# Transposes before the attention fold, down pieces at other blocks, and another order of the product items

## The chip, the cores and the metric

The program runs on eight cores of one Trainium2 chip, each core on its own batch element, with no exchange between them. The time is that of the slowest core in device microseconds. Each core has TensorE (PE; its weight loads are shown as PEld), VectorE (DVE), ScalarE (ACT), GpSimd (POOL) and the queue of SyncE (SP), which issues DMAs. Engines run their own instruction lists and meet only at semaphores.

## The reference

```python
x = x + attn(layernorm(x))      # x: (8, 512, 256), chunked linear attention with decay
x = x + ffn(layernorm(x))
# attn: out + alpha * (reads @ W_read.T); reads from keys shifted by one step,
#       values out @ W_write.T, weights exp(diffs * log(sigmoid(decay))), causal
# ffn:
q = (h @ Wq.T), sim = q . keys ; top 8 of 128 keys twice, top 8 of their 64 sums -> indices (of 4096)
w = silu(h . down[indices]) * softmax(scores)
experts = sum_k w_k * up[indices_k]
mlp = silu(h @ Wg.T) * (h @ Wu.T) @ Wd.T
return mlp + experts
```

## The kernel before

A core holds 512 tokens of 256 features. Attention is dense: `W_write` and `W_read` are folded into one matrix `wc` (`fold_attention`, L374, two halves of its output), xhat is transposed by TensorE (`transposed`, L392) and copied to `xT` by VectorE in two halves, then come scores (`scores`, L409), values v from `xT` and `wc`, and reads. ScalarE copies `wc` out of PSUM (L636), then loads two function tables, computes log gamma and the decay table (L641); GpSimd masks that table (L1316) and VectorE multiplies scores by it (`masked`, L912).

The experts are dense too. For all 4096 experts z = down · x is computed in 32 blocks of 128 (`z(i)`, L512; `silu_of(i)`, L731), in float32 accuracy by three float16 products of a high and a low part. The down table is split into parts in eight pieces of four blocks: `emb_hi(m)` on ScalarE (two copies, L717 and L719), `emb_lo(m)` on GpSimd (L1322). z(4m) waits for emb_lo(m). The up table has eight pieces too, `up_hi_piece` on ScalarE and `up_lo_piece` on VectorE. `table_squares` sums squares for the scales.

The chosen experts' weights are brought into the dense form by one-hot matmuls: `build(n)` on VectorE (L1096) compares the index table with counters (L1114, L1119, L1123), SyncE moves the rows by DMA (L349), and `scatter(n)` on TensorE (L541) fills PSUM for eight of the 128 token positions of each of four tiles. There are 16 scatters, four to a chunk of 128 tokens. For the first six, `keep_late(n)` on ScalarE (L735) copies the second half of the experts out of PSUM.

A product item (`ITEMS`) is one quarter of a chunk over a range of blocks: `product(k)` on VectorE (L1126) multiplies scattered weights by silu(z), `g_hi(k)` on ScalarE (L742) and `g_lo(k)` on VectorE (L1155) split it, `up_proj` on TensorE (L561) multiplies by the up table. Chunk 0's quarters are cut in three ranges of blocks, chunk 1's first two in two; the rest are whole. `g_ready` (L301) says which items a part of `up_proj` waits for.

Every order is written out by hand. Tuples name the block after which a step stands: `DOWN_PIECE_AFTER` (L261) for down pieces 2 to 7, `UP_SQUARES_AFTER` (L262), `KEEP_AFTER` (L263), `UP_PIECE_AFTER` (L255), `SCATTER_AFTER` (L256), `TABLES_AFTER` (L253) for the index table, `THIRD_AFTER` (L258). scatter(0) and (1) stand behind z(15), scatter(2) behind z(17). z(i) reuses the PSUM bank of z(i−3) and waits for its silu. VectorE's list is written line by line (L1172 to L1305).

Of the kernel before, what the change touches and what calls it, by code (L numbers as in the profile page):

```python
# [20 lines left out]
NI = NE // P  # L21
# [15 lines left out]
NDOWN = NPIECE // 2  # L37
# [14 lines left out]
def dense_kernel(nc, x, wwrite, wreadT, scalars, wq, keys, down, up, wg, wu, wd,  # L52
                 ident_d, diffs_d, causal_d, iota_d, rank_d, out):
    ctx = ExitStack()
    with ctx:
# [202 lines left out]
        THIRD_AFTER = 28  # L258
        EXP_AFTER = 6
        H_AFTER = (1, 2)  # L260
        DOWN_PIECE_AFTER = (3, 5, 8, 15, 20, 22)  # L261
        UP_SQUARES_AFTER = (10, 15)  # L262
        KEEP_AFTER = (16, 17, 19, 19, 21, 23)  # L263


# [1 line left out]
        EARLY = 6  # L267
        ITEMS = [(n // 4, n % 4, range(0, NI // 2)) for n in range(EARLY)]
        ITEMS += [(0, n, range(NI // 2, 3 * NI // 4)) for n in range(4)]
        ITEMS += [(1, n, range(0, NI)) for n in (2, 3)]  # L270
        ITEMS += [(0, n, range(3 * NI // 4, NI)) for n in range(4)]
        ITEMS += [(1, n, range(NI // 2, NI)) for n in (0, 1)]

        THIRD, WHOLE, LAST_CUT, ALL_WHOLE = EARLY, EARLY + 4, EARLY + 6, len(ITEMS)
        ITEMS += [(c, e, range(0, NI)) for c in range(2, NCHUNK) for e in range(4)]

# [13 lines left out]

        def before(k):

            return k - 1 if k == ALL_WHOLE else k - 4

        def g_low_done(engine, k):

# [59 lines left out]
        def _(pe):  # L358
# [38 lines left out]
                        last = pe.transpose(dst[:, at:at + P], src[:, q, kc * P:(kc + 1) * P], ident)  # L397
                last.then_inc(sem(done), 1)

            fold_attention(0)  # L400
            pe.wait_ge(sem("ident_in"), 16)
            pe.wait_ge(sem("xhat_first"), 1)
            transposed(bank(0), xhat, 0, "t1_full")
            pe.wait_ge(sem("xhat_second"), 1)
            transposed(bank(1), xhat, 1, "t1_full")
            fold_attention(1)


            def scores(s, first, end):  # L409
# [8 lines left out]
            pe.wait_ge(sem("xT"), 1)  # L418
            scores(0, 0, T // 2)
            scores(1, P, T // 2)  # L420
            pe.wait_ge(sem("xT"), 2)
            scores(0, T // 2, T)
            scores(1, T // 2, T)
# [180 lines left out]
        def _(act):  # L604
            def copy(dst, src, scale=1.0):
                return act.activation(dst, src, ACT.Copy, scale=scale)  # L606
# [133 lines left out]
                copy(p_late[n], bank(4 + 2 * (n % 2), 2).rearrange("p (t i) -> p i t", i=NI)[:, NI // 2:]).then_inc(sem("p_late"), 1)  # L740

            def g_hi(k):  # L742
                act.wait_ge(sem("g32"), k + 1)

                if k == 0:
                    act.wait_ge(sem("z_full"), NI // 2)
                if k == 4:
                    act.wait_ge(sem("z_full"), 3 * NI // 4)
                if k == WHOLE:
                    act.wait_ge(sem("z_full"), NI)  # L750
                if ITEMS[k][0] >= 2:
                    act.wait_ge(sem("up"), ITEMS[k][0] - 1)
                copy(g_part(0, k), g_full(k)).then_inc(sem("g_hi"), 1)
# [20 lines left out]
            for i in range(NI):  # L774
                if i == BLOCKS_RAW:

                    act.wait_ge(sem("h_lo"), NIC)
                if i == BLOCKS_MLP:

                    act.wait_ge(sem("down_full"), 2)  # L780
                silu_of(i)
                if i == TABLES_AFTER:
                    act.wait_ge(sem("tab_full"), 1)
                    copy(tab16[:, 0:2], bank(TABLE_BANK)[:, 0:2 * P].rearrange("p (n t) -> p n t", n=2)).then_inc(sem("tab_ij"), 1)
                    copy(tab16[:, 2], bank(TABLE_BANK)[:, 2 * P:3 * P], P_SCALE).then_inc(sem("tab_hi"), 1)
                if i in H_AFTER:
                    h_hi(NIC - 2 + H_AFTER.index(i))
                if i in DOWN_PIECE_AFTER:
                    emb_hi(2 + DOWN_PIECE_AFTER.index(i))
                if i == EXP_AFTER:  # L790
                    act.wait_ge(sem("esub"), 1)
                    act.activation(esub, esub, ACT.Exp).then_inc(sem("exped"), 1)
                    load_table(ACT.Silu, 4)
                for n, at in enumerate(UP_SQUARES_AFTER):
                    if i == at:
                        table_squares(4 + n)
                for m, at in enumerate(UP_PIECE_AFTER):
                    if i == at:
                        up_hi_piece(m)
                for n, at in enumerate(KEEP_AFTER):  # L800
                    if i == at:
                        keep_late(n)
                        g_hi(n)
                if i == THIRD_AFTER:
                    for k in range(THIRD, WHOLE):
                        g_hi(k)

            for k in range(WHOLE, len(ITEMS)):
                g_hi(k)


# [1 line left out]
        def _(dve):  # L813
# [312 lines left out]
            def product(k):  # L1126

                c, e, blocks = ITEMS[k]
                n = 4 * c + e
                here = slice(blocks[0], blocks[-1] + 1)  # L1130
                from_psum = blocks[0] == 0
                if from_psum:
                    dve.wait_ge(sem("p_full"), n + 1)
                else:
                    dve.wait_ge(sem("p_late"), n + 1)
                if k == 0:
                    dve.wait_ge(sem("z_out"), NI // 2)
                if k == THIRD:
                    dve.wait_ge(sem("z_out"), 3 * NI // 4)
                if k == WHOLE:  # L1140
                    dve.wait_ge(sem("z_out"), NI)
                    dve.wait_ge(sem("emb_lo"), NDOWN)
                if before(k) >= 0:
                    dve.wait_ge(sem("g_hi"), before(k) + 1)
                    g_low_done(dve, before(k))
                t0 = (c * CHUNK + e * QUARTER) * NQ
                probs = (bank(4 + 2 * (n % 2), 2).rearrange("p (t i) -> p i t", i=NI)[:, here] if from_psum else
                         p_late[n][:, blocks[0] - NI // 2:blocks[-1] + 1 - NI // 2])
                dve.scalar_tensor_tensor(g_full(k), probs, col(PROB), silu_z[:, here, t0:t0 + QUARTER * NQ],  # L1149
                                         ALU.mult, ALU.mult).then_inc(sem("g32"), 1)  # L1150
                if from_psum:
                    dve.wait_ge(sem("g32"), k + 1)
                    dve.sem_inc(sem("p_used"), 1)

            def g_lo(k):  # L1155
# [110 lines left out]
            product(10)
            product(11)
            up_lo_piece(6)
            up_lo_piece(7)
            product(12)  # L1270
            product(13)
            g_lo(10)
            g_lo(11)
            g_lo(12)
            product(14)
            g_lo(13)
            product(15)
            g_lo(14)
            product(16)
            g_lo(15)  # L1280
            product(17)
            g_lo(16)
            g_lo(17)
            product(18)
# [23 lines left out]
        @block.gpsimd  # L1308
        def _(pool):
            pool.wait_ge(sem("xhat_first"), 1)  # L1310
            pool.wait_ge(sem("xhat_second"), 1)
            pool.tensor_tensor(xin, xin, xhat, ALU.add).then_inc(sem("xsum"), 1)

            pool.wait_ge(sem("causal_in"), 16)
            pool.wait_ge(sem("decay_exp"), 1)
            pool.tensor_tensor(decay_tab[:, 0:P], decay_tab[:, 0:P], causal, ALU.mult).then_inc(sem("decay_tab"), 1)  # L1316
            kf_hi, gate_hi, up_hi, down_hi = weight_parts(0)
            kf_lo, gate_lo, up_lo, down_lo = weight_parts(1)
            pool.wait_ge(sem("down_hi"), 1)
            pool.tensor_tensor(down_lo, raw_wd, down_hi, ALU.subtract).then_inc(sem("down_lo"), 1)  # L1320

            def emb_lo(m):  # L1322
                pool.wait_ge(sem("emb_hi"), m + 1)
                pool.tensor_tensor(parts[:, m, 1], scaled[:, m % NSCALED], parts[:, m, 0], ALU.subtract).then_inc(sem("emb_lo"), 1)  # L1324

            def h_lo(c):
                pool.wait_ge(sem("h_hi"), c + 1)
                pool.tensor_tensor(h_s[:, 1, c], h32[:, c % 3], h_s[:, 0, c], ALU.subtract).then_inc(sem("h_lo"), 1)

            def zero_rows(n):  # L1330
                pool.wait_ge(sem("sim_full") if n == 0 else sem("topped"), 8 if n == 0 else 2)
# [71 lines left out]
```

## Time and profile before

| | us |
|---|---|
| median of 3 runs | 191.71 (191.56 to 192.5) |
| profiled execution | 193.07 |
| its slowest core (5), first to last instruction | 191.3 |
| its cores' spans | 187.9 to 191.3 |
| busy on core 5: PE, DVE, ACT, POOL | 169.6, 147.8, 122.2, 37.6 |
| chain that ended last, by engine | PE 45%, DVE 27%, ACT 11%, issue 7%, DMA 6% |

The profile shows one execution. A line of the timeline has start, duration, engine, source line, operation, the tiles written and read, the count, and in brackets the idle time of the engine just before it with what released it. The granted clock is TensorE's, 1.00 being 2.4 GHz and 0.50 being 1.2 GHz; it has no other level.

### The profile page before, as it was taken

Reading aid. Unit: us, or ns where it says so; the run is one execution under the profiler, and the core shown is the slowest. Engines: PE = TensorE matmul, PEld = TensorE weight load, DVE = VectorE, ACT = ScalarE, POOL = GpSimd, SP = SyncE. Lnnn points to the kernel's source line nnn. Section 1 sums busy time; section 2 is a strip of 40 time slices with the busy share of each in tenths; the row PEclk is TensorE's granted clock in tenths of the full one; section 3 lists DMA queues with packets and bytes.
Section 4 is the critical chain, followed back from the end, with each engine's and each line's share of the span. In section 5 each row is a group of like instructions: output and inputs, shape, how many; then the busy total and the mean of one; then the engine's idle time right before and its main releaser. Section 6 shows DMA issues by size and latency. Waiting matters only on the chain.

```text
span 191.3 us, 3313 instructions; the slowest of 8 cores (187.9 to 191.3 us)
## 1 busy us (share of the span) xinstructions
PE 169.6 (89%) x1208; PEld 115.8 (61%) x1208; DVE 147.8 (77%) x383; ACT 122.2 (64%) x170; POOL 37.6 (20%) x25
## 2 busy tenths in 40 slices
PE   7089998889999999999599999798895999599994
PEld 2078875544444444843266775453795999599883
DVE  1532689688999999999976999899799899977101
ACT  3057959689999999979758668999624422332000
POOL 0040000000199998008040005310000000000000
PEclk9859999999999999999969999999999999999999
DMA  5799998019930021000220040100100020300000
GB/s 118 208 332 334 348 341 305 16 46 315 356 163 2 7 55 48 3 0 0 57 58 0 6 108 0 43 13 22 36 0 0 3 55 5 84 27 3 27 3 27
DMA packets 6209, 17.11 MB, mean 89 GB/s; under 512 B 1584, under 2 KB 2992, under 8 KB 4784
## 3 DMA queue, kind: packets, MB, share of 16 engines
q1 hardware_dynamic: 5760, 16.10, 26.5%
q10 hardware_dynamic: 432, 0.79, 1.6%
q8 instruction: 10, 0.16, 0.3%
q14 instruction: 7, 0.06, 0.1%
HBM read 13.73 MB, written 0.52 MB: 75 GB/s over the span
## 4 chain that ended last, share of the span: by engine, by line
PE 45%; DVE 27%; ACT 11%; issue 7%; DMA 6%; SPq 1%; ACTq 0%; DVEq 0%; POOL 0%; POOLq 0%
PE psum L364 20%; PE psum L570 11%; PE psum L467 5%; ACT embs L606 5%; DMA zone<-in_wreadT 5%; PE psum L556 4%; DVE late L1149 3%; DVE scaled L1149 3%; ACT zone L733 3%; DVE small L861 2%; DVE embs L308 2%; PE psum L378 2%; DVE small L1114 2%; PE psum L397 1%; DMA one_hot<-small 1%
## 5 line engine op out<-in xcount | busy, mean ns | idle before, releaser
L364 PE MATMUL psum<-small,embs 128*128 128x512 f16 x192 | 45.4, 387 | 2.6 <-ACT zone L733 1.7
L570 PE MATMUL psum<-embs 128*128 128x256 f16 x320 | 41.4, 272 | 2.1 <-ACT embs L606 2.1
L570 PEld LDWEIGHTS psum<-embs 128*128 128x128 f16 x320 | 30.9, 98 | 5.7 <-ACT embs L606 2.2
L364 PEld LDWEIGHTS psum<-small,embs 128*128 128x128 f16 x192 | 18.4, 100 | 24.9 <-ACT zone L733 4.4
L733 ACT ACTIVATE zone<-psum,small 128x512 f32<-128x512 f32 x32 | 21.3, 688 | 8.9 <-PE psum L364 8.9
L1324 POOL TENSOR_TENSOR embs<-scaled,embs 128x1024 f16<-128x1024 f32 x8 | 18.1, 2274 | 38.0 <-ACT embs L606 28.9
L606 ACT ACTIVATE embs<-scaled 128x1024 f16<-128x1024 f32 x14 | 14.8, 1060 | 13.2 <-DVE scaled L1149 12.9
L606 ACT ACTIVATE embs<-late 128x512 f16<-128x512 f32 (+2 forms) x20 | 12.3, 629 | 14.6 <-DVE late L1149 13.7
L364 PE MATMUL psum<-small,late 128*128 128x512 f16 x96 | 20.9, 379 | 0.0
L556 PE MATMUL psum<-one_hot 128*128 128x128 f16 x256 | 18.0, 223 | 2.2 <-DMA one_hot<-small 2.1
L556 PEld LDWEIGHTS psum<-one_hot 128*128 128x128 f16 x256 | 16.9, 114 | 4.1 <-DMA one_hot<-small 2.6
L364 PEld LDWEIGHTS psum<-small,late 128*128 128x128 f16 x96 | 9.3, 98 | 11.4 <-DVE zone L1041 0.3
L308 DVE TENSOR_TENSOR embs<-late,embs 128x512 f16<-128x512 f32 (+2 forms) x20 | 13.5, 689 | 1.1
L570 PE MATMUL psum<-scaled,embs 128*128 128x256 f16 x64 | 11.1, 273 | 3.3 <-ACT embs L606 1.9
L1149 DVE SCALAR_TENSOR_TENSOR late<-psum,small,zone 128x512 f32<-128x512 f32 (+1 forms) x10 | 9.6, 962 | 3.5 <-PE psum L556 3.0
L467 PE MATMUL psum<-one_hot,small 128*128 128x512 f16 x48 | 10.9, 380 | 1.3 <-DVE small L826 0.7
L606 ACT ACTIVATE scaled<-embs,small 128x1024 f32<-128x1024 f32 (+1 forms) x10 | 11.4, 1148 | 0.0
L364 PE MATMUL psum<-zone 128*128 128x256 f16 x96 | 10.8, 273 | 0.0
L1169 DVE SCALAR_TENSOR_TENSOR late<-psum,small,late 128x256 f32<-128x256 f32 x4 | 1.9, 482 | 11.4 <-PE psum L570 11.4
L364 PEld LDWEIGHTS psum<-zone 128*128 128x128 f16 x96 | 9.4, 98 | 1.5
L1320 POOL TENSOR_TENSOR zone<-zone 128x2048 f16<-128x2048 f32 x1 | 4.1, 4092 | 31.4 <-ACT zone L606 31.4
L1149 DVE SCALAR_TENSOR_TENSOR scaled<-psum,small,zone 128x1024 f32<-128x1024 f32 x6 | 7.7, 1282 | 2.9 <-PE psum L556 1.8
(148 smaller groups left out, 273.4 us busy)
## 6 DMA issues: line engine op xcount, KB each, us to landing
embs<-in_down SPq DMA_DIRECT2D x4, 1024.0 KB, 20.7
embs<-in_up SPq DMA_DIRECT2D x4, 1024.0 KB, 11.3
one_hot<-small SPq DMA_DIRECT2D x32, 64.0 KB, 2.0
zone<-in_wg SPq DMA_DIRECT2D x1, 1024.0 KB, 10.3
zone<-in_wu SPq DMA_DIRECT2D x1, 1024.0 KB, 12.6
zone<-in_wd SPq DMA_DIRECT2D x1, 1024.0 KB, 14.7
zone<-in_wq SPq DMA_DIRECT2D x1, 512.0 KB, 9.8
late<-small SPq DMA_DIRECT2D x16, 32.0 KB, 1.9
```

The source lines that it names most:

```text
L308: return engine.tensor_tensor(g_part(1, k), g_full(k), g_part(0, k), ALU.subtract)
L364: last = pe.matmul(dst, stat(s, k), mov(m, k), start=(n == 0), stop=(n == 3 * ks - 1))
L378: last = pe.matmul(bank(2)[:, ec * D:(ec + 1) * D], ww_sb[:, k, ec * P:(ec + 1) * P], wr_sb[:, k, :], start=(k == 0), stop=(k == KC - 1))
L467: last = pe.matmul(bank(PAIR[q] + n), x2s[:, s, k].rearrange("p (t q) -> p q t", q=NQ)[:, q], kf_s[:, m, k, n * 512:(n + 1) * 512], start= ...
L556: last = pe.matmul(bank(4 + 2 * (n % 2) + t // 4)[:, (t % 4) * P:(t % 4 + 1) * P], b_rows(n // 2 % 2, g), a_rows(n // 2 % 2, part, g), sta ...
L570: last = pe.matmul(bank(UP_BANK[c % 2])[:, 0:D], g_s[:, c % 2, m, i, :], up_w(w, i), start=(i == 0 and (m, w) == HALVES[0]), stop=(i == NI ...
L606: return act.activation(dst, src, ACT.Copy, scale=scale)
L733: act.activation(silu_z[:, i], z_bank(i), ACT.Silu, scale=col(Z_IN0 if i < 2 * BLOCKS else Z_IN)).then_inc(sem("z_out"), 1)
L861: dve.tensor_reduce(col(n), v, AX_X, ALU.max, apply_absolute_value=True).then_inc(sem(done), 1)
L1149: dve.scalar_tensor_tensor(g_full(k), probs, col(PROB), silu_z[:, here, t0:t0 + QUARTER * NQ], ALU.mult, ALU.mult).then_inc(sem("g32"), 1)
L1320: pool.tensor_tensor(down_lo, raw_wd, down_hi, ALU.subtract).then_inc(sem("down_lo"), 1)
L1324: pool.tensor_tensor(parts[:, m, 1], scaled[:, m % NSCALED], parts[:, m, 0], ALU.subtract).then_inc(sem("emb_lo"), 1)
```

## The change

At the start of TensorE's list, both halves of the fold move behind the first half scores of tiles 0 and 1; the transposes come first. On ScalarE the down pieces 4, 5, 6 and 7 stand behind blocks 11, 15, 15 and 18 instead of 8, 15, 20 and 22, the second squares of the up table behind block 13 instead of 15, and the copies of the index table ahead of silu(10) instead of behind it. GpSimd's last down piece waits for the second low up piece. The items of chunk 0's last quarter of blocks (four, over 8 blocks each) are numbered ahead of chunk 1's two whole quarters; VectorE still multiplies the two whole ones first (`PRODUCTS`), but splits chunk 0's four before them, and ScalarE takes g_hi in the order of the numbers.

```diff
-        DOWN_PIECE_AFTER = (3, 5, 8, 15, 20, 22)
-        UP_SQUARES_AFTER = (10, 15)
+        DOWN_PIECE_AFTER = (3, 5, 11, 15, 15, 18)
+        UP_SQUARES_AFTER = (10, 13)
...
         ITEMS += [(0, n, range(NI // 2, 3 * NI // 4)) for n in range(4)]
+        ITEMS += [(0, n, range(3 * NI // 4, NI)) for n in range(4)]
         ITEMS += [(1, n, range(0, NI)) for n in (2, 3)]
-        ITEMS += [(0, n, range(3 * NI // 4, NI)) for n in range(4)]
         ITEMS += [(1, n, range(NI // 2, NI)) for n in (0, 1)]
-        THIRD, WHOLE, LAST_CUT, ALL_WHOLE = EARLY, EARLY + 4, EARLY + 6, len(ITEMS)
+        THIRD, LAST_CUT, WHOLE, ALL_WHOLE = EARLY, EARLY + 4, EARLY + 8, len(ITEMS)
+        PRODUCTS = [k for k in range(len(ITEMS)) if k < LAST_CUT] + [WHOLE, WHOLE + 1]
         ITEMS += [(c, e, range(0, NI)) for c in range(2, NCHUNK) for e in range(4)]
+        PRODUCTS += [k for k in range(LAST_CUT, len(ITEMS)) if k not in PRODUCTS]
+        def multiplied(engine, k):
+            engine.wait_ge(sem("g32"), PRODUCTS.index(k) + 1)
...
-            return k - 1 if k == ALL_WHOLE else k - 4
+            return -1 if k in (WHOLE, WHOLE + 1) else k - 1 if k == ALL_WHOLE else k - 4
...
-            fold_attention(0)
             pe.wait_ge(sem("ident_in"), 16)
             pe.wait_ge(sem("xhat_first"), 1)
             transposed(bank(0), xhat, 0, "t1_full")
             pe.wait_ge(sem("xhat_second"), 1)
             transposed(bank(1), xhat, 1, "t1_full")
-            fold_attention(1)
...
             scores(0, 0, T // 2)
             scores(1, P, T // 2)
+            fold_attention(0)
+            fold_attention(1)
             pe.wait_ge(sem("xT"), 2)
...
-                silu_of(i)
                 if i == TABLES_AFTER:
                     act.wait_ge(sem("tab_full"), 1)
...
+                silu_of(i)
...
-            for k in range(WHOLE, len(ITEMS)):
+            for k in range(LAST_CUT, len(ITEMS)):
                 g_hi(k)
...
-            product(10)
-            product(11)
+            product(WHOLE)
+            product(WHOLE + 1)
             up_lo_piece(6)
+            for k in range(LAST_CUT, WHOLE):
+                product(k)
             up_lo_piece(7)
-            product(12)
-            product(13)
-            g_lo(10)
-            g_lo(11)
-            g_lo(12)
-            product(14)
-            g_lo(13)
-            product(15)
+            for k in range(LAST_CUT, WHOLE):
+                g_lo(k)
+            product(16)
             g_lo(14)
-            product(16)
+            product(17)
             g_lo(15)
-            product(17)
             g_lo(16)
             g_lo(17)
...
             for m in range(3, NDOWN):
+                if m == NDOWN - 1:
+                    pool.wait_ge(sem("up_piece_lo"), 2)
                 emb_lo(m)
```

## Rows read from the trace of the kernel before

**Rows 1.** The cores: span and mean granted clock, of cores 0 and 5.

```profile
core 0: 188.5 us, clock 0.973
...
core 5: 191.3 us, clock 0.973
```

**Rows 2.** The timeline of core 0 behind 12 us: the copy of wc.

```profile
14.31 0.69 ACT L606 ACTIVATE embs<-psum,small 128x512 f32<-128x512 f32 x1 [4.17 <-PE psum L378]
```

**Rows 3.** The timeline of core 5, 9 to 21 us: xhat, fold, transposes, xT, scores.

```profile
9.46 1.10 ACT L620 ACTIVATE embs<-embs,small 128x256 f32<-128x256 f32 x2 [1.11 <-DVE small L853]
...
10.33 2.08 PE L378 MATMUL psum<-zone 128*128 128x256 f32 x4 [5.19 <-DMA zone<-in_wreadT]
...
12.20 1.91 PE L397 MATMUL psum<-small,embs 128*128 128x128 f32 x8
...
13.30 0.69 DVE L909 COPY embs<-psum 128x512 f32<-128x512 f32 x1 [2.91 <-PE psum L397]
...
15.37 4.51 PE L412 MATMUL psum<-embs 128*128 128x256 f32 x24
15.64 0.69 ACT L606 ACTIVATE embs<-psum,small 128x512 f32<-128x512 f32 x1 [3.46 <-PE psum L378]
...
20.58 1.69 DVE L915 TENSOR_TENSOR embs<-psum,embs 128x512 f32<-128x512 f32 x4 [1.94 <-POOL embs L1316]
```

**Rows 4.** The timeline of core 5: GpSimd's down pieces 3 and 4, VectorE's comparisons and up piece.

```profile
85.80 4.22 POOL L1324 TENSOR_TENSOR embs<-scaled,embs 128x1024 f16<-128x1024 f32 x2 [9.12 <-DVE small L1077]
...
88.03 2.27 DVE L1114 TENSOR_TENSOR small<-small 128x512 f16<-128x512 f16 x1
...
107.51 0.42 DVE L1114 TENSOR_TENSOR small<-small 128x512 f16<-128x512 f16 x1
...
123.50 2.50 DVE L826 SCALAR_TENSOR_TENSOR embs<-embs,small 128x1024 f16<-128x1024 f32 x1 [0.57 <-ACT embs L606]
```

**Rows 5.** The chain that ended last on core 5: start, share, what.

```profile
93.04 2.44 DMA one_hot<-small
```

**Rows 6.** The timeline of TensorE: core 0 (first row) and core 5.

```profile
98.60 1.10 PE L556 MATMUL psum<-one_hot 128*128 128x128 f16 x16
...
101.90 1.11 PE L556 MATMUL psum<-one_hot 128*128 128x128 f16 x16
...
124.09 3.05 PE L364 MATMUL psum<-small,embs 128*128 128x512 f16 x12 [1.28 <-ACT zone L733]
...
146.63 2.78 PE L570 MATMUL psum<-embs 128*128 128x256 f16 x24 [2.09 <-ACT embs L606]
...
165.62 0.27 PE L570 MATMUL psum<-scaled,embs 128*128 128x256 f16 x1 [1.93 <-ACT embs L606]
```

**Rows 7.** Windows: busy by engine, granted clock, DMA; core 5, last row core 0.

```profile
10.00:15.00 5.00, 4.67 (x15) 4.03 (x16) 1.74 (x6) 2.14 (x5) 2.34 (x1) 0.50 1.01 322
93.00:101.00 8.00, 5.90 (x43) 3.52 (x42) 6.57 (x9) 5.12 (x6) 2.15 (x1) 0.79 0.24 60
135.00:166.00 31.00, 26.99 (x291) 24.60 (x289) 29.25 (x37) 10.47 (x14) 0.00 (x0) 1.00 0.08 21
...
140.00:150.00 10.00, 7.91 (x65) 6.38 (x63) 8.85 (x14) 4.10 (x6) 0.00 (x0) 0.83 0.01 2
```

**Rows 8.** The timeline of ScalarE on core 5, 83 to 102 us.

```profile
83.73 1.14 ACT L606 ACTIVATE scaled<-embs,small 128x1024 f32<-128x1024 f32 x1
84.90 1.06 ACT L606 ACTIVATE embs<-scaled 128x1024 f16<-128x1024 f32 x1
...
89.32 1.28 ACT L733 ACTIVATE zone<-psum,small 128x512 f32<-128x512 f32 x2
...
96.18 1.91 ACT L647 ACTIVATE late<-embs 128x2048 bf16<-128x2048 f32 x1
...
100.58 0.69 ACT L733 ACTIVATE zone<-psum,small 128x512 f32<-128x512 f32 x1 [2.40 <-PE psum L364]
101.17 0.59 ACT L606 ACTIVATE late<-psum 128x512 f32<-128x512 f32 x1
```

More of the change, by code:

```diff
@@ L742, in g_hi @@
             def g_hi(k):
-                act.wait_ge(sem("g32"), k + 1)
+                multiplied(act, k)
                 if k == 0:
@@ L748, in g_hi @@
                     act.wait_ge(sem("z_full"), 3 * NI // 4)
-                if k == WHOLE:
+                if k == LAST_CUT:
                     act.wait_ge(sem("z_full"), NI)
@@ L785, in _ @@
                     copy(tab16[:, 2], bank(TABLE_BANK)[:, 2 * P:3 * P], P_SCALE).then_inc(sem("tab_hi"), 1)
+                silu_of(i)
                 if i in H_AFTER:
                     h_hi(NIC - 2 + H_AFTER.index(i))
-                if i in DOWN_PIECE_AFTER:
-                    emb_hi(2 + DOWN_PIECE_AFTER.index(i))
+                for m, at in enumerate(DOWN_PIECE_AFTER):
+                    if i == at:
+                        emb_hi(2 + m)
                 if i == EXP_AFTER:
@@ L804, in _ @@
                 if i == THIRD_AFTER:
-                    for k in range(THIRD, WHOLE):
+                    for k in range(THIRD, LAST_CUT):
                         g_hi(k)
-            for k in range(WHOLE, len(ITEMS)):
+            for k in range(LAST_CUT, len(ITEMS)):
                 g_hi(k)
@@ L1151, in product @@
                 if from_psum:
-                    dve.wait_ge(sem("g32"), k + 1)
+                    multiplied(dve, k)
                     dve.sem_inc(sem("p_used"), 1)
@@ L1256, in _ @@
             up_lo_piece(3)
-            for k in range(THIRD, WHOLE - 1):
+            for k in range(THIRD, LAST_CUT - 1):
                 product(k)
             g_lo(5)
-            product(WHOLE - 1)
+            product(LAST_CUT - 1)
             up_lo_piece(4)
@@ L1263, in _ @@
             build(5)
-            for k in range(THIRD, WHOLE):
+            for k in range(THIRD, LAST_CUT):
                 g_lo(k)
-            product(10)
-            product(11)
+            product(WHOLE)
+            product(WHOLE + 1)
             up_lo_piece(6)
+            for k in range(LAST_CUT, WHOLE):
+                product(k)
             up_lo_piece(7)
-            product(12)
-            product(13)
-            g_lo(10)
-            g_lo(11)
-            g_lo(12)
-            product(14)
-            g_lo(13)
-            product(15)
+            for k in range(LAST_CUT, WHOLE):
+                g_lo(k)
+            product(16)
             g_lo(14)
-            product(16)
+            product(17)
             g_lo(15)
-            product(17)
             g_lo(16)
```

## The prediction

> **What bounds the kernel now.** All times are on core 5, the slowest, unless another core is named. I read the cores first, then the chain that ended last, then each engine's timeline around the edited places, then busy time by stretches. Four things are to be seen.
>
> (1) The start. Core 5 starts the copy of `wc` at 15.64, core 0 at 14.31 [rows 2, 3]. What follows behind `wc` (two table loads, the decay table, the masks) starts the masks at 20.58, that is 4.94 later. Core 5 needs 175.7 from its `wc` to its end, core 0 174.2 (191.3 − 15.64, 188.5 − 14.31) [rows 1 to 3]. So the moment of `wc` passes to the end nearly one for one; what differs is (2).
>
> (2) The first scatter. Build 0's first comparison takes 2.27, where its like takes 0.42, since GpSimd subtracts two down pieces from 85.80 to 90.02 [rows 4]. TensorE waits behind it for the last rows by DMA, which end at 95.48 [rows 5], and scatter(2) starts at 101.90. Core 0 starts scatter(2) at 98.60 [rows 6]; laid over core 5 by their `wc` copies (+1.33) that is 99.9, some 1.6 of the rest being the clock (0.79 on core 5 in 93 to 101 [rows 7]: part of it at 1.2 GHz after this stall).
>
> (3) The z blocks. Behind 119 ScalarE has no gap and TensorE waits 1.28 for it at 124.09 [rows 6], with smaller waits behind it.
>
> (4) Between 135 and 166 VectorE is busy 29.25 of 31 [rows 7]; it sets both waits of TensorE there, 2.09 at 146.63 and 1.93 at 165.62 [rows 6]. From 165.62 on TensorE runs through.
>
> **Part A, transposes first.** Now the first half of the fold waits for wreadT and starts at 10.33, four records in 1.87, then eight transposes in 1.71 [rows 3] and the other half of the fold. The stretch 10 to 15 has a granted clock of 0.50 [rows 7]. After the change the transposes wait only for xhat, whose second half ends at 10.56 and whose first is there by about 10.1; they start at about 10.25 and end at 11.95. The first half-copy of xT follows 1.1 after their start (13.30 − 12.20) and takes 0.69: 12.04. At 12.1 come two half scores (four records of 256 and four of 128 columns), and only then all eight fold records. At the upper level a 256-column record costs 4.51 / 20 = 0.22 (sixteen of 256, eight of half that), at the lower 1.87 / 4 = 0.47. The scores are then 1.3 or 2.7, the fold 1.8 or 3.7. From 12.1 this gives a `wc` between 15.4 (all at the upper) and 18.6 (all at the lower). Had the clock risen at 15, as now, about 2.9 of lower level would do 1.4 of the 3.1 and the rest takes 1.7: 16.7, which with the wait is 16.7 against 15.64. I take +1.0; bounds −0.2 and +2.9. It buys nothing: `wc` is what the decay chain waits for, and TensorE's other early work (scores and v) is the same. Where xhat comes later than wreadT, the cost is larger.
>
> **Part B, pieces and table copies.** `TABLES_AFTER` now copies before silu(10), but its successor on VectorE, the table's low part, stands behind a reduction of VectorE's and directly ahead of the comparison at 88.03 [rows 4], and the copies are done by then already: nothing. Piece 4 leaves silu(8) for silu(11), so GpSimd is free at 87.9 and build 0's comparison takes 0.42: rows ready 1.85 earlier, the DMA at 93.6 instead of 95.48.
>
> The Trainium skill ("SBUF — State Buffer", section "SBUF: two separate sides") calls the port that GpSimd and VectorE share an exclusive lock held for a whole instruction. By that rule up_lo(3)'s 2.50 is a blocked 1.3 and comes back when the last piece moves; if it were the instruction's own cost, VectorE would be ready at 134.1 instead of 132.9, and the sum below would be 0.9 higher.
>
> But ScalarE is now full before silu(16). A piece is two copies, 2.14 from the one silu to the next (1.14 and 1.06, overlapping [rows 8]), squares(5) is 1.9. Laid out from silu(11) at 89.32: piece 4 at 89.91, silu(12) and (13) to 93.2, squares(5) to 95.1, silu(14) and (15) to 96.25, piece 5 to 98.4, piece 6 to 100.5, silu(16) 100.5 (now 100.58, where it had waited 2.40 for TensorE [rows 8]). keep_late(0), which scatter(2) waits for, stands behind silu(16): 101.1, and scatter(2) 0.73 later at 101.8 (101.90 now). z(15) waits for silu(12), 92.8 to 94.1; scatters 0 and 1 to 96.0; z(16), z(17) to 98.6 (a z block 1.3, a scatter 0.95 by the spacing of their starts). So the wait of 2.1 at 93.4 goes and one of 3.2 comes at 98.6: net −0.1 here. On a core like 0 it is +1.6.
>
> From there pieces 6 and 7, 4.3 in all, are off ScalarE's stretch behind 113. TensorE's stalls there (1.28 [rows 6], and some 0.85 in two smaller ones beside it) sum to 2.1; I take −2.0. Not more: behind z(28) nothing moved, and its silus, two up pieces and four small copies still outlast TensorE by some 1.3. GpSimd's new wait for up_piece_lo 2 holds only piece 7, wanted by z(28) at 126; it then runs at about 117 to 119, where up_lo(2) may wait 0.5. VectorE's work before the last silu ends at 132.9, 0.3 before it (133.2 instead of 135.15), if the blocked 1.2 of up_lo(3) (2.50 [rows 4]) and 0.5 of waiting come back; so little more than −2.0 can be had.
>
> The clock is the price. At the 2.1 stall the lower level came on core 5 and cost 1.6; the same core's stalls of 2.09 and 1.93 later brought none, the same stall on core 0 did (0.83 in 140 to 150 [rows 7]). A stall of 3.2 I take to bring it, behind scatter(2), where TensorE sets the pace: +1.5, bounds 0 and +2.5. (Core 5 already pays its like before scatter(2); that lies inside the 101.90, which ScalarE now sets.)
>
> **Part C, the order of the items.** Counts and sizes are the same: two of 1024, four of 256, two of 512. VectorE's chain from the last silu to chunk 2's g (165.5) is 30.4, and an instruction's place in it does not shorten it: 0, bounds −0.5 (g_hi of chunk 2 waits for chunk 0's up, which is earlier) and +0.3. Chunk 0's last quarter is ready at +8.7 behind the last silu instead of +11.4, so TensorE's wait of 2.09 goes; but chunk 1's g is ready at +13.6 as before, so it waits 1.7 there instead. It then ends chunk 1 at 13.6 + 14.4 = 28.0 and waits 2.4 for 30.4, where it waits 1.93 now (14.4 is 165.62 − 1.93 − 149.25, chunk 1's start at 146.63 + 2.62). If that brings the lower level, its time lies in the last 23 us, in which TensorE waits for nobody: +1.6, the difference found at scatter(2); bounds 0 and +1.7 (0.83 over 10 us is 3.4 at the lower level, half of it lost [rows 7]).
>
> **The sum.** On the profiled execution: 191.3 + 1.0 − 0.1 − 2.0 + 1.5 + 0 + 1.6 = 193.3, and with the 1.8 around its span 195.1. That execution took 193.07, 1.36 above the median of 191.71; the change of +2.0 on the median gives 193.7.
>
> **Rivals.** (a) Only one of the two stalls brings the lower level in the core that ends last: 191.71 + 2.0 − 1.55 = 192.2. For it: core 5's 1.93 and 2.09 brought none. Against: eight cores take part and the slowest counts. (b) On the other side: the clock stays up on that core at scatter(2) and at chunk 2, and ScalarE's relief is kept whole. Place: z(18) to z(31) and the last 23 us. Price: 191.71 + 1.0 − 2.1 = 190.6, or 190.0 if A costs 0.4 only. It decides where the stalls are under about 1.3, as the one behind z(31) is now, which left the clock up. (c) A is dearer: the clock rises late and `wc` comes 2.5 later: 195.2. (d) The change doesn't do what it says: build 0 stays blocked because emb_lo(3) itself starts late (it waits for the indices, 85.7). Then scatter(0) stands at 95.5; scatter(2) is ScalarE's and stays at 101.8. Nothing of the sum changes, so it has no chance of its own.
>
> **How the numbers follow.** Forecast 0.45 (193.0 to 194.7 its own range), (a) 0.30, (b) 0.15, (c) 0.10. The range 190.9 to 195.0 leaves out most of (b) and half of (c). A measurement of this kernel tells about 0.5% from no change, 1 us. Faster by more than that (under 190.75): 0.19, (b) and a little of (a) with a cheap A. Within: 0.29, most of (a). Slower (above 192.67): 0.52, the forecast, (c), the rest of (a), less the forecast's low end.
>
> **What the profile after would show.** A right: `wc`'s copy 0.5 to 2 later on most cores, the masks 4.94 behind it. B right: build 0's first comparison at 0.42; no DMA wait before scatter(0); a wait of about 3 before scatter(2) on ScalarE's keep_late; no ScalarE wait of 1.3 near 124. C right: the wait before chunk 0's last quarter gone, one of 1.7 before chunk 1, one of 2.4 before chunk 2. Clock right: the lower level on most cores behind scatter(2) and behind chunk 2's start. I am wrong if scatter(2) starts well before 101.8 behind `wc` (86.2 after it), if the stretch behind 165 keeps the upper level, or if `wc` is not later.

## The result and the profile after

| | before | after |
|---|---|---|
| median of 10 runs | 191.83 (191.0 to 192.53) | 194.13 (193.57 to 195.25) |
| ratio, 95% interval | | 1.0127 (1.0099 to 1.0154) |
| profiled execution | 193.07 | 193.97 |
| its slowest core | 5: 191.3 | 1: 192.2 |
| mean over its cores: span | 189.1 | 190.8 |
| mean: start of `wc`'s copy | 14.0 | 16.0 |
| mean: from there to the core's end | 175.1 | 174.8 |

The change costs 2.3 us where 2.0 was forecast. The table's last two lines are the first reading: all that the mean core loses it loses ahead of `wc`; behind it, it even gains 0.4 (175.14 to 174.78). "Behind `wc`" means below: counted from the start of the copy of `wc` on the same core. That is the useful zero here, since the masks start 4.93 to 4.94 behind it on every core, before and after. Source lines of the changed kernel are 4 to 8 higher (L378 is L385, L412 is L417, L556 is L563, L606 is L613, L733 is L740, L1114 is L1122, L1324 is L1328). Executions and cores in which one die ran at a lower clock than the other are left out of every comparison; this leaves six cores of b_alone's profiled execution, four of spread_c's, and two executions each of after_no_a, b_spread and gate_and_pieces_2, which have no interval.

The cores, which answer to [rows 1]:

```profile
core 0: 189.7 us, clock 0.982
core 1: 192.2 us, clock 0.973
core 2: 190.7 us, clock 0.973
...
core 5: 191.8 us, clock 0.973
core 6: 189.0 us, clock 0.981
```

Start of core 5 in the timeline, beside [rows 3] (start, duration, engine, line, operation, tiles, count, idle time before and its releaser):

```profile
10.18 1.94 PE L404 MATMUL psum<-small,embs 128*128 128x128 f32 x8 [5.28 <-DVE embs L865]
...
12.15 2.77 PE L417 MATMUL psum<-embs 128*128 128x256 f32 x8
...
14.75 1.89 PE L385 MATMUL psum<-zone 128*128 128x256 f32 x8
...
16.74 0.69 ACT L613 ACTIVATE embs<-psum,small 128x512 f32<-128x512 f32 x1 [4.61 <-PE psum L385]
```

Core 5 does step A as forecast: transposes at 10.18, half scores at 12.15, the copy at 16.74 (16.7). The other cores paid more. Core 1's copy starts at 17.12, 7.3 behind the end of its xhat; over the cores that distance was 5.1 and is 6.95.

VectorE and GpSimd of core 5 at build 0 and build 1, beside [rows 4]:

```profile
89.11 0.42 DVE L1122 TENSOR_TENSOR small<-small 128x512 f16<-128x512 f16 x1
89.64 0.76 DVE L1127 TENSOR_TENSOR small<-small 128x512 f16<-128x512 f16 x2
...
93.35 2.32 DVE L1127 TENSOR_TENSOR small<-small 128x512 f16<-128x512 f16 x1
```

```profile
86.88 2.14 POOL L1328 TENSOR_TENSOR embs<-scaled,embs 128x1024 f16<-128x1024 f32 x1 [9.10 <-DVE small L1085]
93.25 2.14 POOL L1328 TENSOR_TENSOR embs<-scaled,embs 128x1024 f16<-128x1024 f32 x1 [4.23 <-ACT embs L613]
```

Build 0's first comparison takes 0.42, as forecast. Piece 4 now runs at 93.25, and the block went with it: one comparison of build 1 takes 2.32.

TensorE of core 5, scatters 0 to 2, beside [rows 5, 6], and the ScalarE work that scatter(2) waits for, beside [rows 8]:

```profile
95.11 2.08 PE L563 MATMUL psum<-one_hot 128*128 128x128 f16 x32
97.02 2.75 PE L371 MATMUL psum<-small,embs 128*128 128x512 f16 x12
102.85 1.45 PE L563 MATMUL psum<-one_hot 128*128 128x128 f16 x16 [3.08 <-ACT late L613]
```

```profile
97.26 1.16 ACT L613 ACTIVATE scaled<-embs,small 128x1024 f32<-128x1024 f32 x1
98.45 1.06 ACT L613 ACTIVATE embs<-scaled 128x1024 f16<-128x1024 f32 x1
99.41 1.14 ACT L613 ACTIVATE scaled<-embs,small 128x1024 f32<-128x1024 f32 x1
100.58 1.06 ACT L613 ACTIVATE embs<-scaled 128x1024 f16<-128x1024 f32 x1
101.55 0.67 ACT L740 ACTIVATE zone<-psum,small 128x512 f32<-128x512 f32 x1
102.12 0.59 ACT L613 ACTIVATE late<-psum 128x512 f32<-128x512 f32 x1
```

The DMA wait before scatter(0) is gone, and one of 3.07 to 3.10 on the late copy stands before scatter(2) on all eight cores (forecast 3.2). It starts 86.0 to 86.1 behind `wc` (86.2). On ScalarE one sees pieces 5 and 6 back to back ahead of silu(16) and the late copy.

The waits of core 5 behind that, beside [rows 6]; there is no ScalarE wait of 1.3 near 124 any more:

```profile
135.42 0.28 PE L577 MATMUL psum<-scaled,embs 128*128 128x256 f16 x1 [1.35 <-ACT zone L740]
...
149.24 0.27 PE L577 MATMUL psum<-scaled,embs 128*128 128x256 f16 x1 [1.27 <-DVE embs L315]
...
166.14 0.27 PE L577 MATMUL psum<-scaled,embs 128*128 128x256 f16 x1 [2.47 <-ACT embs L613]
```

Chunk 0's last quarter waits for nothing, chunk 1 waits 1.27 (forecast 1.7), chunk 2 2.47 (2.4). The clock by stretches of core 5, then of core 2, beside [rows 7]; columns are the stretch, its length, busy time of each engine, then the granted clock, the DMA share and GB/s:

```profile
100.00:110.00 10.00, 7.15 (x55) 4.92 (x56) 5.78 (x14) 7.85 (x12) 3.86 (x2) 0.83 0.01 2
...
140.00:150.00 10.00, 8.73 (x95) 7.82 (x94) 9.87 (x17) 4.77 (x8) 0.00 (x0) 1.00 0.00 0
160.00:170.00 10.00, 7.53 (x85) 6.85 (x83) 8.76 (x11) 3.04 (x3) 0.00 (x0) 1.00 0.16 44
```

```profile
100.00:110.00 10.00, 8.26 (x80) 6.59 (x81) 7.22 (x19) 9.50 (x14) 2.75 (x2) 1.00 0.03 7
...
140.00:150.00 10.00, 8.73 (x95) 7.81 (x94) 9.48 (x14) 4.35 (x6) 0.00 (x0) 1.00 0.01 2
160.00:170.00 10.00, 7.53 (x70) 6.37 (x68) 7.17 (x7) 2.11 (x2) 0.00 (x0) 0.83 0.19 53
```

Core 5 fell to 1.2 GHz behind scatter(2) and not behind chunk 2's start, core 2 the other way round. Such a drop to 0.50 is called a fall below. Read so for each core, falls stand like this (the fall at the very start left out):

| behind the wait of | before | after |
|---|---|---|
| scatter(0), 1.8 to 2.1; after: scatter(2), 3.1 | 4 of 8 | 6 of 8 |
| chunk 0's last quarter, 2.1; after: chunk 1, 1.3 | 7 of 8 | 0 of 8 |
| chunk 2, after: 2.5 | 0 of 8 | 1 of 8 |

Time behind `wc` comes in steps by this: after, 173.35 with no fall (core 6), 174.9 to 175.1 with one. Before, 174.2 to 174.5 without the fall at the scatter (all of these have the one at the last quarter), 175.7 to 176.2 with it. The slowest core of before, 5, is the only one whose clock did not fall at the last quarter.

### The profile page after: what moved, and what is told of

Read it like the earlier page. It is cut to its first block, busy times and chain, and to the rows that moved or that the text cites. A ratio compares the mean times of both kernels' runs of the same rounds, so it can differ in the third digit from the quotient of the medians.

```text
span 192.2 us, 3312 instructions; the slowest of 8 cores (189.0 to 192.2 us)
## 1 busy us (share of the span) xinstructions
PE 170.1 (88%) x1208; PEld 116.4 (61%) x1208; DVE 146.8 (76%) x383; ACT 121.7 (63%) x170; POOL 36.8 (19%) x25
## 4 chain that ended last, share of the span: by engine, by line
PE 48%; DVE 27%; ACT 12%; issue 9%; DMA 3%; DVEq 0%; POOL 0%; ACTq 0%; POOLq 0%
PE psum L371 22%; PE psum L577 11%; PE psum L474 5%; PE psum L563 4%; DVE late L1157 3%; ACT zone L740 3%; DMA embs<-in_x 3%; DVE embs L315 3%; DVE scaled L1157 3%; ACT embs L613 2%; ACT scaled L613 2%; PE psum L404 2%; PE psum L417 2%; DVE one_hot L1131 1%; PE psum L385 1%
## 5 line engine op out<-in xcount | busy, mean ns | idle before, releaser
L740 ACT ACTIVATE zone<-psum,small 128x512 f32<-128x512 f32 x32 | 21.4, 689 | 7.0 <-PE psum L371 6.9
L1328 POOL TENSOR_TENSOR embs<-scaled,embs 128x1024 f16<-128x1024 f32 x8 | 17.3, 2157 | 34.7 <-DVE embs L834 15.8
L613 ACT ACTIVATE embs<-late 128x512 f16<-128x512 f32 (+2 forms) x20 | 12.2, 631 | 17.0 <-DVE late L1157 15.6
L613 ACT ACTIVATE embs<-scaled 128x1024 f16<-128x1024 f32 x14 | 14.7, 1055 | 11.3 <-DVE scaled L1157 11.1
L563 PE MATMUL psum<-one_hot 128*128 128x128 f16 x256 | 18.0, 224 | 3.1 <-ACT late L613 3.1
L563 PEld LDWEIGHTS psum<-one_hot 128*128 128x128 f16 x256 | 17.2, 115 | 4.8 <-issue 3.6
L474 PE MATMUL psum<-one_hot,small 128*128 128x512 f16 x48 | 10.9, 380 | 1.3 <-DVE small L834 0.7
L613 ACT ACTIVATE scaled<-embs,small 128x1024 f32<-128x1024 f32 (+1 forms) x10 | 11.4, 1154 | 0.0
L577 PEld LDWEIGHTS psum<-scaled,embs 128*128 128x128 f16 x64 | 6.2, 98 | 6.7 <-ACT embs L613 2.6
L1324 POOL TENSOR_TENSOR zone<-zone 128x2048 f16<-128x2048 f32 x1 | 4.1, 4091 | 31.4 <-ACT zone L613 31.4
```

The costliest lines, as they stand in the source:

```text
L474: last = pe.matmul(bank(PAIR[q] + n), x2s[:, s, k].rearrange("p (t q) -> p q t", q=NQ)[:, q], kf_s[:, m, k, n * 512:(n + 1) * 512], start= ...
L563: last = pe.matmul(bank(4 + 2 * (n % 2) + t // 4)[:, (t % 4) * P:(t % 4 + 1) * P], b_rows(n // 2 % 2, g), a_rows(n // 2 % 2, part, g), sta ...
L577: last = pe.matmul(bank(UP_BANK[c % 2])[:, 0:D], g_s[:, c % 2, m, i, :], up_w(w, i), start=(i == 0 and (m, w) == HALVES[0]), stop=(i == NI ...
L740: act.activation(silu_z[:, i], z_bank(i), ACT.Silu, scale=col(Z_IN0 if i < 2 * BLOCKS else Z_IN)).then_inc(sem("z_out"), 1)
```

## The experiments

All are the kernel before with the edit shown, unless said otherwise. Beside each time stands that of the kernel before on the same chip. "The mean over the cores" is that of all eight cores' spans.

### a_alone

```diff
-            fold_attention(0)
...
-            fold_attention(1)
...
             scores(1, P, T // 2)
+            fold_attention(0)
+            fold_attention(1)
```

> The kernel before with only the transposes and half scores moved ahead of the fold. Theory (the order delays wc, and wc sets the decay chain): the copy of wc 6.5 to 7 us behind the end of VectorE's half of xhat, where it is 5.1 on average before; time +1.5 to +2.0, some 193.5. Rival (the start is indifferent, the loss lies in the z blocks): within 0.5 us of before, 191.8.

Measured: 195.08 against 192.82, ratio 1.0117 (1.0083 to 1.0152), +2.3 where +1.5 to +2.0 was expected. The mean over the cores rose from 189.3 to 191.4, and the mean start of `wc` from 14.0 to 16.2. `wc` stands 6.1 to 7.4 behind xhat on seven cores and 9.5 on core 5, whose timeline shows why (VectorE, GpSimd, TensorE):

```profile
8.56 2.34 POOL L1312 TENSOR_TENSOR embs<-embs 128x1024 f32<-128x1024 f32 x1 [8.12 <-ACT embs L620]
...
9.18 1.74 DVE L906 TENSOR_TENSOR small<-small 128x1 f32<-128x1 f32 x1
...
11.67 2.90 PE L410 MATMUL psum<-embs 128*128 128x256 f32 x8 [1.65 <-DVE embs L909]
```

A VectorE instruction on one column takes 1.74, where it takes 0.15 on core 1, and ends with GpSimd's at 10.9. It holds xT's copy, the half scores wait for that, and now the fold stands behind them. A alone gives the whole cost of the change, through `wc`.

### fold_mid and fold_first

fold_mid: transposes, then both halves of the fold, then the half scores. fold_first: both halves ahead of the transposes.

```diff
+            # fold_mid
-            fold_attention(0)
...
             transposed(bank(1), xhat, 1, "t1_full")
+            fold_attention(0)
             fold_attention(1)
...
+            # fold_first
             fold_attention(0)
+            fold_attention(1)
...
-            fold_attention(1)
```

> The kernel before with the transposes first and the fold right behind them, ahead of the scores. Theory (the half scores ahead of the fold are what A costs, 1.3 to 2.7 us of TensorE at either clock): wc as in the kernel before within 0.5 us, time 192.0 to 193.2. Rival (it is the restart of TensorE on transposes, with a later rise of the clock): the cost of A stays, 194.3 or more.

> The kernel before with both halves of the fold ahead of the transposes. Theory (wc sets the decay chain, whatever stands ahead of the fold on TensorE delays it): the copy of wc 1.5 us earlier against wreadT's arrival, as the transposes no longer stand between; scores come later and become the bound, so the time gains 0.5 to 1.5: 191.0 to 192.0 beside 192.5. Rival (any order that holds the transposes back costs as much): no gain, or slower by 1.

Measured: ratio 0.999 (0.9958 to 1.0022) and 1.0005 (0.9969 to 1.004). In fold_mid `wc` stands 4.4 to 5.6 behind xhat, 5.1 in the mean, as before. So starting with the transposes is free; A's cost is the two half scores ahead of the fold. In fold_first `wc` comes 3.1 to 4.2 behind xhat, 1.4 earlier in the mean, and nothing is won, against the 0.5 to 1.5 expected, as the time behind `wc` grows by as much: 175.6 to 175.9 on the cores without a fall at the scatter. The masks still start 4.93 behind the early `wc`, but TensorE's scores start at 15.14, hardly earlier than before (15.37 [rows 3]), and behind them VectorE waits 1.09 for TensorE (at 23.59), where it had no such wait:

```profile
13.52 0.69 ACT L606 ACTIVATE embs<-psum,small 128x512 f32<-128x512 f32 x1 [1.41 <-PE psum L378]
...
14.30 0.69 DVE L909 COPY embs<-psum 128x512 f32<-128x512 f32 x1 [3.97 <-PE psum L397]
...
15.14 4.84 PE L412 MATMUL psum<-embs 128*128 128x256 f32 x24
```

(fold_first, core 5: `wc`, first half of xT, all the scores.) The order before was balanced: a later `wc` costs in full, an earlier one gives nothing.

### b_alone

```diff
-        DOWN_PIECE_AFTER = (3, 5, 8, 15, 20, 22)
-        UP_SQUARES_AFTER = (10, 15)
+        DOWN_PIECE_AFTER = (3, 5, 11, 15, 15, 18)
+        UP_SQUARES_AFTER = (10, 13)
...
             for m in range(3, NDOWN):
+                if m == NDOWN - 1:
+                    pool.wait_ge(sem("up_piece_lo"), 2)
```

The table copies are moved as in the change.

> The kernel before with only the pieces, the squares, the table copies and GpSimd's wait moved. Theory: scatter(2) waits 3.1 us for ScalarE as in the changed kernel, the ScalarE stall near 124 is gone, the clock falls behind scatter(2) on most cores; net -0.5 to +0.5 us, some 191.8 (as the forecast had it, with one fall only). Rival (this part carries the loss of 2.3): 193.5 or more.

Measured: 192.57 to 194.67, ratio 1.0067 (1.0039 to 1.0095), more than expected, though the mean over all cores rose by only 0.25 (189.57 against 189.32). Core 0, scatter(2) and two stretches:

```profile
99.89 1.87 PE L556 MATMUL psum<-one_hot 128*128 128x128 f16 x16 [3.09 <-ACT late L606]
```

```profile
96.00:106.00 10.00, 6.91 (x50) 4.42 (x49) 5.90 (x14) 7.94 (x12) 4.26 (x2) 0.83 0.03 8
138.00:148.00 10.00, 7.91 (x87) 7.13 (x85) 9.53 (x17) 3.14 (x7) 0.00 (x0) 1.00 0.01 2
...
163.00:173.00 10.00, 9.64 (x88) 8.39 (x89) 6.25 (x7) 2.11 (x2) 0.00 (x0) 0.83 0.11 33
```

The end of z comes 117.0 behind `wc` without a fall at the scatter (117.0 to 117.2 before), and 118.2 to 118.6 with one, where core 5 of before has 119.0. But the wait of 2.1 at chunk 0's last quarter stays, now with a fall behind it on 2 of the 6 cores; on the other 4 the clock fell behind chunk 2's start. There it costs all of its 1.5, while a fall at the last quarter shortens the wait before chunk 2 (0.8 on core 0 of before, 1.93 on core 5, which had none). Two falls that count give 176.6 to 176.9 behind `wc` (cores 0 and 5): the slowest core pays, the mean hardly.

### c_alone

The order of the items alone, as in the diff of the change.

```diff
         ITEMS += [(0, n, range(NI // 2, 3 * NI // 4)) for n in range(4)]
+        ITEMS += [(0, n, range(3 * NI // 4, NI)) for n in range(4)]
         ITEMS += [(1, n, range(0, NI)) for n in (2, 3)]
-        ITEMS += [(0, n, range(3 * NI // 4, NI)) for n in range(4)]
```

> The kernel before with only the new order of the product items. Theory: VectorE's chain is as long as before, the wait before chunk 0's last quarter goes, one of about 1.3 comes before chunk 1 and one of 2.4 before chunk 2: 191.5 to 192.5, the upper end if the lower clock follows the wait of 2.4. Rival: TensorE's saved wait is kept, -2 us, 189.8.

Measured: ratio 0.9997 (0.9963 to 1.0031); the mean over all cores fell by 0.6 (188.68 against 189.32). TensorE's waits of core 0:

```profile
132.07 0.28 PE L577 MATMUL psum<-scaled,embs 128*128 128x256 f16 x1 [1.34 <-ACT zone L740]
...
145.90 0.27 PE L577 MATMUL psum<-scaled,embs 128*128 128x256 f16 x1 [1.29 <-DVE embs L315]
...
162.80 0.27 PE L577 MATMUL psum<-scaled,embs 128*128 128x256 f16 x1 [2.46 <-ACT embs L613]
```

No fall behind the 1.29 on any core, one behind the 2.46 on 2 of 8. Without a fall the time behind `wc` is 173.4 to 173.7, some 0.8 below before's 174.2 to 174.5; with one behind chunk 2 it is 175.0 (core 4). What the old order gives without any fall shows on core 7 of fold_mid, which has both of its waits:

```profile
142.60 2.78 PE L570 MATMUL psum<-embs 128*128 128x256 f16 x24 [2.07 <-ACT embs L606]
...
161.58 0.27 PE L570 MATMUL psum<-scaled,embs 128*128 128x256 f16 x1 [1.94 <-ACT embs L606]
```

Its granted clock is 1.00 behind both, and it ends 173.55 behind `wc`. So the order itself is worth next to nothing, as the prediction said, and most of the 0.8 is the missing fall. C trades a cheap fall that came on most cores for a dear one that came on fewer here.

### after_no_a

The changed kernel with the fold where it was.

```diff
+            fold_attention(0)
             pe.wait_ge(sem("ident_in"), 16)
...
             transposed(bank(1), xhat, 1, "t1_full")
+            fold_attention(1)
...
-            fold_attention(0)
-            fold_attention(1)
```

> The changed kernel with the fold back in its old places. Theory: the loss goes with it, 192.0 to 192.7 (194.1 less 1.5 to 2). Rival (the parts' costs lie in the later stalls): stays at 193.5 or above.

Measured: 192.95 and 193.25, against 191.94 to 193.18; mean over the cores 188.9 against 189.3. The expected 192.0 to 192.7 was counted from a chip on which the kernel before takes 191.83; here it takes 192.82, so the loss did go. Every wait of the changed kernel is there (3.07 to 3.10 before scatter(2), 2.46 before chunk 2); falls behind the first on 4 cores, behind the second on 4, both on 3: 176.3 to 176.4 behind `wc`, against 173.3 to 173.4 with none. That step of 3.0 prices a fall at 1.5. B and C together thus leave the mean core no slower. Whether they cost the slowest one anything, two executions don't tell.

### b_spread and spread_c

b_alone with one piece less ahead of scatter(2); spread_c has C's order too.

```diff
-        DOWN_PIECE_AFTER = (3, 5, 11, 15, 15, 18)
+        DOWN_PIECE_AFTER = (3, 5, 11, 18, 19, 22)
```

> The kernel before with piece 4 behind block 11 and the squares behind 13 as in the change, but pieces 5, 6 and 7 behind blocks 18, 19 and 22. Theory (the loss of the moved pieces is ScalarE's load ahead of silu(16) and keep_late(0)): no wait of 3.1 before scatter(2), no DMA wait before scatter(0), scatter(2) 83.0 to 83.5 behind wc instead of 86.1 and the lower clock behind it rare; time 1.5 to 3 below before, 189.5 to 191. Rival (VectorE's chain takes the gain, or the pieces stall TensorE later): within 0.5 of before.

> b_spread together with the new order of the product items. Theory: the item order adds 0 to -0.5, on the cores where the wait before chunk 0's last quarter brings the lower clock today; 189.0 to 190.8. Rival: the wait of 2.4 before chunk 2 brings the lower clock in the last 23 us and costs up to 1.5: 191 to 192.

Measured: b_spread 196.39 and 198.64 against 191.2 to 192.9; spread_c ratio 1.0223 (1.0135 to 1.031). Both expectations missed by far: the new places bring a collision. Core 0 of b_spread:

```profile
97.12 1.14 PE L556 MATMUL psum<-one_hot 128*128 128x128 f16 x16
...
102.48 2.14 POOL L1325 TENSOR_TENSOR embs<-scaled,embs 128x1024 f16<-128x1024 f32 x1 [9.85 <-ACT embs L606]
102.97 2.21 DVE L308 TENSOR_TENSOR embs<-late,embs 128x512 f16<-128x512 f32 x1
...
105.19 2.32 POOL L1325 TENSOR_TENSOR embs<-scaled,embs 128x1024 f16<-128x1024 f32 x1 [0.56 <-ACT embs L606]
105.55 2.57 DVE L1120 TENSOR_TENSOR small<-small 128x512 f16<-128x512 f16 x2
...
111.98 1.25 PE L556 MATMUL psum<-one_hot 128*128 128x128 f16 x15 [3.16 <-DMA one_hot<-small]
```

The wait before scatter(2) is gone: it starts at 97.12, 83.1 behind `wc`, so ScalarE's pieces were its cause. But two of GpSimd's pieces now fall on VectorE's split and comparisons (2.21 for 0.69, 2.57 for 0.76), the rows of a later build come late, and a wait of 3.1 to 3.3 moves to scatter(4) on all cores, with a fall behind it (on three of spread_c's four).

### pool_gate, gate_and_pieces, gate_and_pieces_c

On the chip of these three runs the granted clock is 0.81 on every core from about 20 to 181 us (a third reading, beside the 1.00 and 0.50 of the other rows), and the kernel before takes 207 us.

```diff
+            # pool_gate, in the loop of emb_lo
+                if m == 4:
+                    pool.wait_ge(sem("rows_built"), 1)
...
+            # gate_and_pieces, besides
-        DOWN_PIECE_AFTER = (3, 5, 8, 15, 20, 22)
+        DOWN_PIECE_AFTER = (3, 5, 8, 15, 18, 20)
+                if m == 6:
+                    pool.wait_ge(sem("up_piece_lo"), 1)
+                if m == 7:
+                    pool.wait_ge(sem("up_piece_lo"), 2)
```

gate_and_pieces_c adds C's order.

> The kernel before with one wait more: GpSimd's fifth piece (number 4) waits until build 0's rows are made. Theory (the first comparison is blocked by GpSimd, and the moved piece bought that at the price of ScalarE): the comparison takes 0.42, the DMA wait of 2.0 before scatter(0) falls to 0.3, scatter(2) 83.3 to 84 behind wc, the lower clock behind scatter(0) becomes rare; time 0.5 to 1.5 below before, some 191. Rival (the late rows are not what holds scatter(2), or the piece now blocks VectorE's next steps as long): within 0.4 of before.

> pool_gate with pieces 6 and 7 behind blocks 18 and 20 (20 and 22 before), and GpSimd's pieces 6 and 7 waiting for the first and the second low up piece, so that they don't meet build 2 and 3. Theory: the relief of ScalarE behind block 20 is had without the load ahead of silu(16): the first scaled product 115.5 to 116.5 behind wc (117.6 before on cores without the lower clock); time 1.5 to 3 below before, 189.5 to 191. Rival (VectorE takes the gain as it did with the pieces at 18, 19 and 22): 191 or more.

> gate_and_pieces with the new order of the product items. Theory: the wait of 2.1 before chunk 0's last quarter becomes one of 1.3 before chunk 1, the one before chunk 2 grows from 1.94 (where the clock stayed up) to 2.46; the sum within 0.5 of gate_and_pieces. Rival (the lower clock behind chunk 2's start decides): 0.5 to 1.5 slower than gate_and_pieces.

Measured: ratios 0.9998 (0.9983 to 1.0013), 0.9929 (0.9902 to 0.9957) and 0.9934 (0.9905 to 0.9963). pool_gate missed its 0.5 to 1.5, but decides nothing at full clock: here TensorE is busy all 40 of the 40 us from 60 to 100, so releasing build 0 can't show. Pieces 6 and 7 moved ahead, with their two waits on GpSimd, are worth 1.4 even so, the low end of what was expected; TensorE's busy time from 100 to 140 rises from 38.4 to 39.3 (core 1 of both). C's order adds nothing to that, within the 0.5 expected.

### gate_and_pieces_2

The same kernel as gate_and_pieces, on another chip.

> The kernel before with GpSimd's piece 4 held until the first one-hot table stands, and the down pieces split at blocks 3, 5, 8, 15, 18 and 20 (pieces 6 and 7 held behind the two products ahead of them); once more, for its time beside the kernel before on a chip whose clock reaches 2.4 GHz. Theory (what costs in the change is its half scores ahead of the fold and its blocks 10 and 11 on ScalarE ahead of the copy that scatter(2) waits for; the release of build 0 itself is worth its 2 us): scatter(2) 83 to 84 us behind the copy of wc, as the wait on GpSimd ahead of scatter(0) goes and none of 3 us comes in its place; span minus wc 172 to 173.5 where no fall of the clock stands behind a scatter, and the time 1.5 to 3 us below the kernel before (ratio 0.985 to 0.992). Rival (TensorE's own work is the bound behind the scatters and only the place of the wait moves): within 0.5 us of the kernel before, with a wait of over 1.5 us ahead of scatter(2) or (4) and a fall of the clock behind it in half of the cores.

Measured: 191.97 and 192.96, below all seven of before, 193.43 to 194.47; the medians of everything run are 193.12 and 193.67. Mean over the cores 188.6 against 190.0. Core 1, TensorE:

```profile
100.05 1.12 PE L556 MATMUL psum<-one_hot 128*128 128x128 f16 x16 [1.12 <-ACT late L606]
```

```profile
131.64 0.28 PE L570 MATMUL psum<-scaled,embs 128*128 128x256 f16 x1 [2.02 <-ACT zone L733]
...
162.63 0.27 PE L570 MATMUL psum<-scaled,embs 128*128 128x256 f16 x1 [1.93 <-ACT embs L606]
```

The wait before scatter(2) is 1.1 to 1.2 on seven cores and 1.73, for rows by DMA, on core 0, with no fall behind it on any. On the four cores of die 1 scatter(2) starts 83.8 to 84.3 behind `wc`, near the theory's 83 to 84; on die 0 it is 86.3 to 86.9, and there the clock is at 0.81 for 15 us from 20 and again from 47, on die 1 for 6 to 9 us each. Core 6, with no fall, ends 172.05 behind `wc`, 1.5 below core 7 of fold_mid (173.55), which had none either. But ScalarE now ends z with a wait of 2.02 in place of 1.34, and six cores fell there and again at chunk 2: of the mean's 1.4, the slowest core keeps some 0.5 to 1.2. The theory wanted 172 to 173.5 behind `wc` on every core without a fall at a scatter; only core 6 is there, the others stand at 174.0 to 176.3, with those falls or, on core 0, with its later scatter(2). The kernel is the best of this study, by less than the 1.5 to 3 expected.

## Why the prediction came out as it did

**The total** (193.7, measured 194.13) was near in part by luck. A was sized too small, and what stands behind `wc` too dear: for B, C and their falls the forecast has −0.1 − 2.0 + 1.5 + 0 + 1.6 = +1.0, and the mean core measured −0.4. The two errors nearly cancel.

**A, +1.0: mis-sized.** For core 5 the laid-out order was exact (16.7 and 16.74), but the term was taken from a core in which `wc` moved little (1.1; core 1's moved 4.2). The mean core lost 1.8 between xhat and `wc`, and A alone costs 2.3. The bounds (−0.2 to +2.9) held it. "Buys nothing" and "passes to the end" were right.

**B, −0.1 and −2.0: right for core 5.** Scatter(2) at 86.0 to 86.1, its wait, the freed build 0: as forecast. The relief, from scatter(2) to the end of z on a core without a fall, is 30.9 in b_alone against 32.7: −1.8. But on such a core scatter(2) also starts 1.8 later (86.05 against 84.3 behind `wc`; the prediction has +1.6 for a core like 0), so z ends where it did, at 117.0. B gained only on the four cores that had a fall at the scatter before, and with the new fall it gained 0.3 there (end of z at 118.98 and 118.68 behind `wc` on core 5); the sum took it for the slowest core whichever that would be. The lock decided up_lo(3) as the Trainium skill has it ("SBUF — State Buffer", "SBUF: two separate sides"): its 2.50 [rows 4] is 1.28 in the changed kernel, where no piece of GpSimd's stands beside it (core 5):

```profile
125.64 1.28 DVE L834 SCALAR_TENSOR_TENSOR embs<-embs,small 128x1024 f16<-128x1024 f32 x1
```

**The clock behind scatter(2), +1.5: right in size**, 175.0 against 173.35; it came on six cores of the changed kernel, three of six in b_alone and four of eight in after_no_a.

**C, 0, with +1.6 for the clock behind chunk 2: this step failed.** The waits came as laid out (1.27 for 1.7, 2.47 for 2.4). But the fall behind chunk 2 came on 1 core of 8 (2 of 8 in c_alone, 4 of 8 in after_no_a, all four of spread_c), so the stretch behind 165 kept the upper level on seven cores, one of the prediction's own signs of being wrong. And the step took the 2.09 before the last quarter as one that leaves the clock up, because it does on core 5. On the other seven it does not; core 0's 0.83 in 140 to 150 [rows 7] stood in the very evidence. So C removed a fall from seven cores and gave the time behind `wc` 0.8 back. In place of +1.6 stands about −0.8, with +1.5 on those cores where the clock falls behind chunk 2; how often that is differs from run to run, and nothing here shows what decides it.

**The sum as measured**, for the mean core of the profiled executions: +0.2 for a later xhat (8.86 to 9.05), +1.8 for A, −0.4 behind `wc` (B and C with their falls, 175.14 to 174.78) = +1.6, its 189.1 to 190.8. The slowest core of the median run adds some 0.7 to that: it is picked among eight cores that draw a late `wc` and a fall each by itself. That part was not separated further. The parts alone, +2.3, +1.3 and 0, don't add up to 2.3. The reason I hold likeliest, not shown by a run of its own: b_alone keeps two waits of about 2 us behind z, and one of them brought a fall on every one of its six cores; with C's order there is one such wait, and it brought a fall on 1 of 8 cores of the changed kernel, 2 of 8 of c_alone and 4 of 8 of after_no_a. The four cores of spread_c, which all fell there, speak against it.

**The rivals.** What the profiled cores show is (a)'s clock, one fall, with (c)'s dearer A. (b) needed no fall and a cheap A; core 6 shows its clock, 173.35, but starts `wc` 1.9 later. (d) was right to have no chance.

## What to carry to other kernels

Lay a moved step out on each core, not on the slowest one alone: here that core was the exception in what its clock did, and below the mean in how far `wc` moved. Where cores are alike but for their start, count time from a common event (`wc` here); the falls of the clock then appear as steps of 1.5 us. Work that stands ahead of a critical product is paid in full even where TensorE does no more of it, and a wait cured on one engine should be followed to the engine that fills the hole.

## What the hardware showed that was not expected

The length of a wait alone did not decide whether the clock fell: over all cores not held at 0.81, 0 of 161 waits of 1.0 to 1.5 us had a fall behind them, 29 of 57 of 1.5 to 2.0, 40 of 62 of about 2.1, 11 of 28 of about 2.5 (all before chunk 2), 24 of 34 of about 3.1. Nor does the place decide it: before the last quarter, the same 2.1 brought a fall on 7 of 8 cores of before, 8 of 8 of a_alone and of fold_first and 6 of 8 of fold_mid, but on 2 of 6 of b_alone, 1 of 8 of b_spread and neither of two in gate_and_pieces_2. What does decide it stays open.

A VectorE instruction with two inputs in SBUF and a GpSimd piece block each other whatever the size: one column took 1.74 for 0.15 (a_alone), a comparison 2.57 for 0.76 (b_spread), and in gate_and_pieces_2 a GpSimd piece that starts under a VectorE instruction took 3.04 for 2.14 (core 0):

```profile
90.86 1.22 DVE L1123 TENSOR_TENSOR one_hot<-small 128x2048 f16<-128x2048 f16 x1
91.03 3.04 POOL L1324 TENSOR_TENSOR embs<-scaled,embs 128x1024 f16<-128x1024 f32 x1 [1.94 <-DVE small L1119]
...
92.00 2.08 DVE L1222 TENSOR_TENSOR small<-small 128x1 f32<-128x1 f32 x1
```

A VectorE reduction with one input over 2048 columns was not held up: it took 2.28 beside a GpSimd piece (core 5 of the changed kernel, at 86.72) and 2.29 with none beside it (core 0 of b_spread, at 96.53).
